# Running recurrent layers, attention and experts of different row groups in one unrolled pipeline

## The diff under test

The loop and its blocks become one unrolled program. Work is placed on a common time scale of slots: each part of a stage (a generator, called a belt) yields the place at which its next instructions are due, and each engine's list is made by taking the earliest one of all its belts. Time mix of one group and layer starts in every slot from 0 to 31, its channel mix a slot later; attention of group i spans four slots, and its experts the four or so after that, beside recurrent work of the next pair. PSUM is divided anew: one bank each for time mix, channel mix, the experts' products and the experts' sums, and four for attention. Norms are done on GpSimd wholly, except for the statistics. The experts' up and gate weights are multiplied once at the start, so that the gate is taken from the input; the result is multiplied by the expert's weight on GpSimd and by the up product, read from PSUM, on VectorE. Sigmoids are computed through tanh, and attention and experts work on one group at a time instead of two.

```diff
+TIME_MIX = {"norm": .02, "xT": .08, "h": .10, "dh": .12, "mk": .13, "mr": .15, "mv": .17, "k": .17, "kp": .20, ...
+ATTENTION = {"xT": .41, ... "scores": .60, "max": .62, ... "exp": 1.315, "pv": 1.38, ...
+EXPERT_START, EXPERT_ROUND = .75, 1.72
+UNIT_AT = [[.07, .21, .42, .77, .92, 1.07, 1.22, 1.37], [.07, .20, .40, .55, .70, 1.05, 1.19, 1.33]]
+ROUND_END = [1.47, 1.43]
+
+def interleave(*belts):
+    due = [next(belt, None) for belt in belts]
+    while any(at is not None for at in due):
+        first = min((at, n) for n, at in enumerate(due) if at is not None)[1]
+        due[first] = next(belts[first], None)
...
-        ps = [ctx.enter_context(nc.psum_tensor(f"ps{s}", [P, 4, N], F32)) for s in range(STREAMS)]
+        TB = ctx.enter_context(nc.psum_tensor("TB", [P, N], F32))
+        CB = ctx.enter_context(nc.psum_tensor("CB", [P, N], F32))
+        GB = ctx.enter_context(nc.psum_tensor("GB", [P, N], F32))
+        ZB = ctx.enter_context(nc.psum_tensor("ZB", [P, N], F32))
+        AB = ctx.enter_context(nc.psum_tensor("AB", [P, 4, N], F32))
...
+        def time_mixes():
+            for K in range(PAIRS * PAIR_SLOTS):
+                yield K, K % 2, K % PAIR_SLOTS // 2, LAYERS * (K // PAIR_SLOTS) + K % PAIR_SLOTS // 2
...
+        def attention_groups():
+            for i in range(COUNT):
+                yield i, i % 2, i // 2, PAIR_SLOTS * (i // 2 + 1) + LAYERS * (i % 2)
+        def expert_rounds():
+            for i, s, p, start in attention_groups():
+                for j in range(ROUNDS):
+                    yield i, s, j, ROUNDS * i + j, start + LAYERS + EXPERT_START + EXPERT_ROUND * j
...
-        with nc.Fori(0, PAIRS) as pair:
...
             @block.gpsimd
+                def normed(dst, src, mean_var, small, step, ready):
+                    shifted, minus, root = small
+                    n = done(nc.gpsimd.tensor_scalar(shifted[:, :], mean_var[:, :, 1], EPS, 1.0, ALU.add, ALU.mult), step)
+                    nc.gpsimd.tensor_scalar(minus[:, :], mean_var[:, :, 0], -1.0, 0.0, ALU.mult, ALU.add)
+                    pool.wait_ge(step, n)
+                    n = done(nc.gpsimd.tensor_tensor(root[:, :], shifted[:, :], HALF[:, :], ALU.pow), step)
+                    pool.wait_ge(step, n)
+                    for b in range(ROWS):
+                        last = nc.gpsimd.tensor_scalar(dst[:, b, :], src[:, b, :], minus[:, b:b + 1], root[:, b:b + 1],
+                                                       ALU.add, ALU.mult)
+                    last.then_inc(ready, 1)
...
+                            nc.gpsimd.tensor_tensor(silu[u % 2][:, :], silu[u % 2][:, :], wbs[:, e % 3, :],
+                                                    ALU.mult).then_inc(one["weighed"], 1)
...
             @block.tensor
+                            yield place
...
+                            product(GB[:, :], WE[:, UNITS + u, :], xT[:, :]).then_inc(one["g_ready"], 1)
+                            yield place + .05
+                            pe.wait_ge(one["silu"], n + 1)
+                            product(GB[:, :], WE[:, u, :], xT[:, :]).then_inc(one["up"], 1)
+                            yield place + .10
+                            pe.wait_ge(one["t_out"], n + 1)
...
+                interleave(merged_weights(), time_mixing(), channel_mixing(), attention_inputs(), attention(), experts())
...
             @block.vector
+                            if u < SHARED:
+                                dve.wait_ge(one["silu"], n + 1)
+                            else:
+                                dve.wait_ge(one["weighed"], EXPERTS * r + u - SHARED + 1)
...
+                            nc.vector.scalar_tensor_tensor(t_e[u % 2][:, :], GB[:, :], VECS[:, bup:bup + 1],
+                                                           silu[u % 2][:, :], ALU.add, ALU.mult).then_inc(
+                                one["t_out"], 1)
...
+                interleave(constants(), ahead(), time_mixing(), channel_mixing(), attention(), weights(), experts())
```

More of the change, by code:

```diff
@@ new lines, in network @@
+        xb = per_stream("xb", [P, ROWS, P])
+        ctxs = sb("ctxs", [P, N])
+        xaT = sb("xaT", [P, N])
+        qn = sb("qn", [P, N])
+        km = sb("km", [P, 4, N])
+        vz = sb("vz", [P, ROWS * 4, PADDED])
+        ow = sb("ow", [P, PADDED])
+        probs = sb("probs", [P, GROUPS, N])
+        kbias = sb("kbias", [P, COUNT * ROWS])
+        bsp = sb("bsp", [P, N], F32R)
+        smax = sb("smax", [P, 4, 32])
+        mT = sb("mT", [P, GROUPS, P], F32R)
+        hT = sb("hT", [P, N])
@@ new lines, in network @@
+        inv = sb("inv", [P, N])
+        xm = hT[:, :].rearrange("p (b t) -> p b t", b=ROWS)
+        a_stats = sb("a_stats", [P, ROWS, 6])
+        a_mvar = sb("a_mvar", [P, ROWS, 2])
+        a_small = [sb("a_" + name, [P, ROWS]) for name in ("veps", "minus", "rstd")]
+        y = sb("y", [P, ROWS, P])
+        xo = sb("xo", [P, ROWS, P])
+        xT = sb("xT", [P, N])
+        silu = [sb(f"silu{k}", [P, N]) for k in range(2)]
+        t_e = [sb(f"t_e{k}", [P, N]) for k in range(2)]
+        wbs = sb("wbs", [P, 3, N])
@@ L164, in flat, with by_row @@
             return t[:, :, :].rearrange("p b t -> p (b t)")
+        def by_row(t):
+            return t.rearrange("p (b t) -> p b t", t=P)
         ee = den = dh
         zz = [inner(t) for t in pp]
[L169 to L183, removed]
+        vv = [by_row(t[:, :]) for t in mk]
+        num = vv
+        wx_raw = kf
+        bias_raw = [inv[:, :], hT[:, :]]
+        wup_T = probs
         setup = {n: ctx.enter_context(nc.semaphore("set_" + n)) for n in
-                 ("loads", "dup_loads", "pads", "consts", "own", "half", "wx", "we", "ones")}
+                 ("loads", "small", "bias", "wx", "wxo", "we", "pads", "own", "half", "ones", "consts", "pe", "turned",
+                  "merged", "merged_consts", "heads")}
@@ L237, in ahead_root @@
[L237 to L240, removed]
+        sig = {n: [ctx.enter_context(nc.semaphore(f"{n}{s}")) for s in range(STREAMS)] for n in PAIR_SIGNALS}
+        one = {n: ctx.enter_context(nc.semaphore(n)) for n in SIGNALS}
+        used = list(setup.values()) + w_loaded + [q for pair in sig.values() for q in pair] + list(one.values())
@@ new lines, in contexts_in, with rows_out @@
+                def contexts_in():
+                    for i, s, p, start in attention_groups():
+                        yield start - 2.5
+                        if i:
+                            sp.wait_ge(one["a_kv"], 2 * i)
+                        sp.dma_start(ctxs[:, :], ctxT[:, N * i:N * (i + 1)]).then_inc(one["ctx_loaded"], 16)
+                def rows_out():
+                    for i, s, p, start in attention_groups():
+                        yield start + 2 * LAYERS + .5
+                        sp.wait_ge(one["xo_ready"], i + 1)
+                        sp.dma_start(out[ROWS * i:ROWS * (i + 1), :, :].rearrange("b t c -> t b c"), xo[:, :, :]).then_inc(
+                            one["stored"], 16)
@@ new lines, in tables, with merged_weights @@
+                def tables():
+                    for K in range(PAIR_SLOTS * (PAIRS + 1) + 3 * LAYERS):
+                        yield K + LOGS
+                        nc.scalar.preload_act_table_set("natural_log_exp_and_others")
+                        yield K + SILUS
+                        nc.scalar.preload_act_table_set("silu_and_others")
+                def merged_weights():
+                    yield 2.30
+                    act.wait_ge(setup["pe"], 1)
+                    for half in range(2):
+                        last = nc.scalar.activation(wup_T[:, half, :], AB[:, half, :], ACT.Identity)
+                    last.then_inc(setup["turned"], 1)
+                    yield 3.30
+                    act.wait_ge(setup["pe"], 2)
+                    for half in range(2):
+                        nc.scalar.activation(WE[:, UNITS + 4 * half:UNITS + 4 * (half + 1), :].rearrange(
+                            "p u c -> p (u c)"), AB[:, 2 + half, :], ACT.Identity)
+                    nc.scalar.activation(BGATE[:, 0:SHARED], GB[:, 0:SHARED], ACT.Identity,
+                                         bias=VECS[:, VEC_SBG:VEC_SBG + 1])
+                    for e in range(EXPERTS):
+                        last = nc.scalar.activation(BGATE[:, SHARED + e:SHARED + e + 1],
+                                                    GB[:, SHARED + e:SHARED + e + 1], ACT.Identity,
+                                                    bias=VECS[:, VEC_BG + e:VEC_BG + e + 1])
+                    last.then_inc(setup["merged"], 1)
@@ new lines, in receptance, with attention_inputs @@
+                def receptance():
+                    for K, c, m, n in channel_mixes():
+                        yield K + CHANNEL_MIX["sig"]
+                        act.wait_ge(sig["cr"][c], n + 1)
+                        nc.scalar.activation(sr[c][:, :], CB[:, :], ACT.Tanh, scale=.5).then_inc(sig["sig"][c], 1)
```

(64 more changed lines are left out.)

1518 lines of the change are left out of this document (771 added, 747 removed).

## The program it belongs to

```python
x = layernorm(x, ln0_w, ln0_b)
for l in range(4):                              # recurrent layers
    h = layernorm(x, ln1_w[l], ln1_b[l]); hh = time_shift(h)
    k, v = mix(h, hh, tmk) @ Wk.T, mix(h, hh, tmv) @ Wv.T
    sr = sigmoid(mix(h, hh, tmr) @ Wr.T)
    x = x + (sr * wkv(time_decay[l], time_first[l], k, v)) @ Wo.T    # wkv: scan over time
    h = layernorm(x, ln2_w[l], ln2_b[l]); hh = time_shift(h)
    kf = square(relu(mix(h, hh, cmk) @ Wck.T))                       # 512 features
    x = x + sigmoid(mix(h, hh, cmr) @ Wcr.T) * (kf @ Wcv.T)
x = _layernorm(x0 + x)
x = _layernorm(x + attention(x, ctx, bias))     # softmax(q k / sqrt(8) + bias) v, then Wo
for j in range(2):                              # rounds of 6 experts and 2 shared units
    weights = softmax over the top 2 of (x @ router_W[j] + router_b[j])
    h = x @ Wup[e] + bup[e]
    h = silu(h @ Wg[e] + bg[e]) * h
    z = sum_e weights[e] * (h @ Wdown[e] + bdown[e]) + the two shared units
    y = x + z; x = y * rsqrt(mean(y * y) + EPS) * norm_w[j]
x = _layernorm(x_before_experts + x)
```

## Where the time went without the edit

| | |
|---|---|
| time, median of 3 runs | 1794.15 us (1793.97 to 1796.92) |
| the profiled execution: its own time, and its span | 1795.36 us, 1793.7 us |
| mean granted clock of TensorE | 0.807 |
| busy: TensorE matmul | 1251.3 us, 70% of the span |
| busy: VectorE | 1168.8 us, 65% |
| busy: ScalarE | 763.4 us, 43% |
| busy: GpSimd | 133.4 us, 7% |

### Profiler output for the unedited kernel

How to read it: one execution, slowest core, us unless ns; L and a number is a source line. 1 busy time by engine, 2 the same in 40 slices (tenths; PEclk the granted TensorE clock), 3 DMA queues, 4 the chain that set the end, 5 groups by cost and what they waited for, 6 DMA issues and landing times. The chain is left out here.

```text
span 1793.7 us, 21440 instructions
## 1 busy us (share of the span) xinstructions
PE 1251.3 (70%) x8064; PEld 808.1 (45%) x8064; DVE 1168.8 (65%) x3020; ACT 763.4 (43%) x1138; POOL 133.4 (7%) x140
## 2 busy tenths in 40 slices
PE   1567668889266677788926666878873667677986
PEld 0344446555144445555514434565541444455553
DVE  4888853555688884356568887435656888644656
ACT  1455543435254554343425544435333455442532
POOL 2000000010000000000010000001010000000001
PEclk9787777889677887798958877779895888777988
DMA  4000000000000000000000000000000000000000
GB/s 150 1 1 1 1 24 2 1 1 1 25 1 1 1 6 18 2 1 1 1 25 1 0 1 6 19 2 1 1 1 25 1 1 0 7 19 1 1 1 12
DMA packets 14741, 16.15 MB, mean 9 GB/s; under 512 B 2191, under 2 KB 11805, under 8 KB 14493
## 3 DMA queue, kind: packets, MB, share of 16 engines
q1 hardware_dynamic: 13564, 9.35, 1.8%
q10 hardware_dynamic: 1056, 5.24, 0.8%
HBM read 12.49 MB, written 2.10 MB: 8 GB/s over the span
## 5 line engine op out<-in xcount | busy, mean ns | idle before, releaser
L388 PE MATMUL ps<-CONST,xn 128*128 128x128 f32 x320 | 82.9, 418 | 294.3 <-DVE xn L792 181.8
L398 PE MATMUL ps<-mk,W 128*128 128x512 f32 x320 | 191.4, 735 | 59.1 <-DVE mk L807 59.1
L370 POOL TENSOR_TENSOR rstd<-veps,HALF 128x4 f32<-128x4 f32 x96 | 98.9, 1031 | 1335.8 <-DVE veps L784 1165.2
L388 PEld LDWEIGHTS ps<-CONST,xn 128*128 128x128 f32 x320 | 54.5, 208 | 314.3 <-DVE xn L792 181.5
L615 ACT ACTIVATE hp<-ps,VECS 128x512 f32<-128x512 f32 x64 | 49.7, 777 | 269.8 <-PE ps L388 269.8
L914 DVE TENSOR_REDUCE smax<-ps 128x16 f32<-128x2048 f32 x32 | 73.2, 2286 | 115.9 <-PE ps L482 115.9
L393 PE MATMUL ps<-W,kf 128*128 128x128 f32 x1024 | 127.4, 278 | 16.0 <-ACT kf L625 16.0
L398 PEld LDWEIGHTS ps<-mk,W 128*128 128x128 f32 x320 | 71.2, 236 | 146.4 <-issue 135.3
L393 PEld LDWEIGHTS ps<-W,kf 128*128 128x128 f32 x1024 | 119.0, 192 | 22.1 <-ACT kf L625 22.1
L398 PE MATMUL ps<-mr,WE 128*128 128x512 f32 x256 | 126.2, 616 | 0.0
L701 ACT ACTIVATE kf<-ps,kbias 128x2048 f32<-128x2048 f32 x32 | 62.9, 1967 | 128.5 <-PE ps L504 128.5
(11 more groups left out here) (163 smaller groups left out, 2610.8 us busy)
## 6 DMA issues: line engine op xcount, KB each, us to landing
W<-wl ACTq DMA_DIRECT2D x4, 832.0 KB, 5.5
x<-xs SPq DMA_DIRECT2D x10, 256.0 KB, 3.1
ctxs<-ctxT SPq DMA_DIRECT2D x8, 256.0 KB, 3.4
kf<-bias_rows SPq DMA_DIRECT2D x8, 256.0 KB, 2.8
out<-xn SPq DMA_DIRECT2D x8, 256.0 KB, 2.3
WE<-we ACTq DMA_DIRECT2D x1, 1536.0 KB, 8.9
ROWB<-rows SPq DMA_DIRECT2D x1, 268.0 KB, 5.3
WX<-wx ACTq DMA_DIRECT2D x1, 192.0 KB, 7.7
```

Of the source, the lines that this page charges most:

```text
L370: nc.gpsimd.tensor_tensor(rstd[s][:, :], veps[s][:, :], HALF[:, :], ALU.pow).then_inc(sig["rstd"][s], 1)
L388: last = nc.tensor.transpose(ps[s][:, bank, b * P:(b + 1) * P], src[s][:, b, :], IDENT)
L398: return nc.tensor.matmul(ps[s][:, bank, :], w, src, start=start, stop=stop)
```

## Expected

Dependency chains set the time before, and the expert unit's chain through one PSUM bank was the new limit; 30 to start, 8 x 27, 24 x 37 and 12 x 29 make 1482, with queueing 1490 us, range 1370 to 1670.

## On the chip

Change in run time: +26.2%.

The kernel with the change took 2265.05 us (median of 4 runs, 2259.83 to 2267.37) against 1794.06 us: 1.262 times as long, 95% interval 1.260 to 1.264. The forecast was 1490 us. The profiled execution has a span of 2263.4 us.

The account below looks back on a forecast made before the run.

Parts of the forecast that it names:

- what leaves VectorE: VectorE: norms' scaling, one of two multiplications of each expert and small steps, about 55 us for a pair, leaving some 29 us a slot.
- the slots with recurrent work alone would take 27 us: First 8 of 44 slots: 27 us each, from 215.9 us of recurrent slots for a pair over 8.
- the expert's chain of 6 us: Expert unit through one PSUM bank: three products of 0.62 us, three ScalarE passes, a VectorE pass, handoffs; 53 us a round.
- the end, with attention and experts alone: Last 12 slots: 29 us each, a group's expert chain and its last norms over four slots.
- 39 us a slot at the clock of before, less at a higher one: TensorE in a full slot: 312.8 us of work for a pair, an eighth of it in each slot.
- the overlap in a full slot: The 24 slots with all three stages: estimated at 35 to 38 us each, entered in the sum as 37.
- The case that the forecast named for a slower end: In-order queues and the single expert bank stretch full slots to 52 us, 1842 us in all; slower by over 0.2%: chance 0.12.
- GpSimd's norms: Norms moved to GpSimd: about 3 us each, from the 1.03 us power and four passes near 0.29 us; GpSimd under half busy.

## Review

### Why the prediction was wrong

The change made the kernel 471 us slower mainly because it put the products of each stage through one PSUM bank, one at a time, where the kernel before ran them back to back through four banks for each stream. Most products then wait some 0.7 to 0.8 us until their bank has been read, and TensorE idles between them. Its granted clock is at the lower of its two levels, 1.2 GHz, for more of the time: the mean is 0.728 instead of 0.807, with 0.70 in the slots with recurrent work alone and 0.50 all through the last round of experts. At that level a float32 product of 128x512 takes 2.04 to 2.08 us, where it took 0.9 in a back-to-back row before the change and 1.12 to 1.13 by itself where the clock was high.

With everything but recurrent work left out the kernel took 1385 us; a bank for each product took 244 us off it, products that only fill the gaps took 154 off, and both together 323. In the last round of experts fillers took 83.2 us to 60.8, and a later down product with a bank for each product took it to 41.8. In the slots with all three stages, the largest part of the miss, the cause is shown in part only (below).

- Right: what leaves VectorE. The forecast counted on some 29 us of VectorE in a full slot (one with all three stages); it is 28 (681.51 us over 24 slots). But no stretch is limited by VectorE. The work of each engine was counted, and the waits between its instructions only in the experts.
- Wrong: that the slots with recurrent work alone would take 27 us, as before. The diff shows the key, receptance and value products in one bank and four feature products in another, each with a wait for the read of the last. The forecast looked for that chain only in the experts. These slots took 40.6 us. With everything else left out a slot took 41.2 us in the mean, and with banks and clock given back 31.4; a slot of the kernel before takes 25.2, and what makes the rest was not separated.
- Wrong in size: the expert's chain of 6 us. It was seen as the new limit, but each product was priced at 0.62 us, the mean of a row, when a product leaves two rows; and the down product, which stands between one unit and the next in TensorE's list, was left out. With fillers and a clock of 0.89 a unit took 6.35 us, so the number came out near by luck: TensorE's products make 3.9 us of it instead of 1.9, but ScalarE makes two passes and not three, and the handoffs are far shorter than the sum left room for. At the clock that the chain itself brings about, a unit took 9.25 us, and the end, with attention and experts alone, 573 us instead of 348.
- Wrong: TensorE's work of "39 us a slot at the clock of before, less at a higher one". A full slot of 37 us needed that higher clock. With more work on offer the clock did not rise: it was 0.78 in the full slots, and TensorE's work took 40.4 us of each, 43.3 from slot 16 to 31. In recurrent work alone, fillers brought the clock from 0.61 to 0.94 between 350 and 1050 us.
- Wrong: the overlap in a full slot, forecast at 37 us and measured at 55.8. From slot 16 to 31 it took 58.3 us, where recurrent work alone took 41.3 and recurrent work with attention 43.4; so the experts add 15 us a slot. The forecast let the stages fill each other's gaps. Between recurrent work alone and the full slot TensorE's work grew by 20.6 us (22.7 to 43.3) and its idle time shrank by 3.6 only (18.6 to 15.0). Each engine walks one list, and a wait of one chain holds up the next instruction of another: in one place the transposes of a recurrent slot started 9.0 us late behind the experts' products and waits. Putting only the experts' down product later in the list took 176 us off the whole, and 4.4 off a full slot, 3.4 of them TensorE's own time at a clock of 0.85 instead of 0.78. Spreading the experts' places on top of that gave 12, little above the scatter of the runs. How the rest divides between the low clock, the single banks and the order of the lists stays open: in full slots no bank is free to try it.
- The case that the forecast named for a slower end, full slots of 52 us by queueing and the single expert bank, came nearest in kind, at a chance of 0.12; it too kept 27 and 29 us for the other slots, and so ended at 1842 us.
- GpSimd's norms were not the main cause, though one took 3.4 to 5.2 us and not some 3: the kernel before with its norms scaled on GpSimd took 52 us more, and the changed kernel with its recurrent norms scaled on VectorE again took 50 us more, not less. The other engines had room: VectorE is busy for 43% of the span, ScalarE for 34%, GpSimd for 23%.

The Trainium skill, page "TensorE: Matmul & The Clock Gate", section "A second HAM failure mode: psum-queue depth-cycling", tells of a kernel in which short idles of TensorE between groups of products that cycle through PSUM made the clock go back and forth between its two levels. The traces agree that short idles go with a low clock: waits of 0.69 to 0.84 us in an expert's chain go with a granted clock of 0.50, and filling them with 0.89. They differ in that the clock did not go back and forth in that round but stayed at the lower level.

### What to carry to other kernels

Overlapping the stages did not pay here, since each lost the buffers that let its products run back to back. Count the PSUM banks of each chain before and after, and price the chain by latency (product, handoff, read) with the clock that its gaps will bring, not by busy time. Then compare the busiest engine's work at that clock with the slot that is forecast: 40.4 us of TensorE could not fit into 37. Read from the trace how many rows one product leaves before a row's mean is used as its price. Where engines walk one list in order, look at each place where one chain's wait stands ahead of another's ready work; moving one product behind the next was worth 176 us here, and moving the whole of channel mix forward cost 157.

### What the runs showed of the hardware that was not expected

- Work that nobody reads can shorten a kernel: 44 rows more in the last round of experts, and it took 60.8 us instead of 83.2; the kernel before gained 0.75% by fillers at its slots' starts.
- In the last round of experts TensorE waited no longer than 0.84 us at a time within the units, and the granted clock stayed at 0.50 all the same. Moving the experts' down product into one of these waits brought the clock to 0.69.
- GpSimd's four scaling passes of a norm took 1.74 us in one place where VectorE was waiting, and 3.62 us in one where VectorE worked on its mixes (610 ns a pass in the mean of the recurrent norms, 447 for the norm behind attention).
- GpSimd's product of two 128x512 tensors took 1.26 to 1.29 us, VectorE's 0.69. The Trainium skill, page "GPSIMD Engine Reference", section "When to use GPSIMD", calls GpSimd about twice as slow for elementwise work on two inputs; the traces agree.
